# A transformer block with a staircase first stage, x1 added inside the FFN's sum, and row steps given out by length

## The diff under test

It does four things. (1) The first stage becomes one loop of 31 steps; step k does the layer norm of tile k, the transposes of tile k - 1, one of the 16 `up` groups (from step 5), `down` of tile k - 9 and the two halves of `v_tile` k - 15. All x tiles are asked for at the start, Ws2 only behind the fourth of them and the value weights behind the eighth. (2) The normalised x1 is no longer made by ScalarE in a buffer of its own: x1 is loaded straight into the sum's tile Y, and the addition behind the out-projection multiplies it by its inverse deviation. The row that is then missing (output bias and the value bias's part) is added in PSUM by one further matmul over 6 rows per half tile, from `bo6` in SBUF and a constant `sel`. (3) Steps of the row generator yield their length, and a unit takes 1.15 of length (0.75 when blocked) in place of one or two steps; `drain` takes a row step at every fourth fill in place of every third. (4) The reserves in the rate of the fills are 30, 16 and 1 units in place of 26, 12 and 1.

```diff
-        load(0, 4)
         tid = s.dma("gpsimd", "id", ...)
         twr = s.dma("gpsimd", "wr", ...)
+        load(0, 4)
...
-        load(4, 12)
+        load(4, 16)
-        tws2 = s.dma("gpsimd", "ws2", ...)
+        tws2 = s.dma("gpsimd", "ws2", ..., wait=[x_tok[3]])
...
-        ln1(0, 4)
-        up(0)
-        ln1(4, 8)
-        up(1)
...
-        down(0)
-        load(12, 16)
-        ln1(8, 12)
-        up(2)
-        down(1, range(0, 4))
...
-        ln1(12, 16)
-        up(3)
...
-        down(2, range(4, 8))
...
-        down(3, range(8, 12))
-        self.tok_flag1 = self.router(...)
...
-        values(12, 16)
+        UP, DOWN, VAL = 5, 9, 15
+        for k in range(16 + VAL):
+            v = value(k - VAL) if 0 <= k - VAL else iter(())
+            if k < 16:
+                ln1(k)
+            if 0 <= k - 1 < 16:
+                turn(k - 1)
+            if 0 <= k - UP < 16:
+                up((k - UP) // 4, (k - UP) % 4)
+            next(v, None)
+            if 0 <= k - DOWN < 16:
+                down(k - DOWN)
+            next(v, None)
...
@@ post_rows
-        for tt in range(4):
-            i = 4 * b + tt
-            xb = self.xb(tt)
-            t = s.on("scalar", lambda e, xb=xb, i=i: e.activation(
-                xb, xb, AF.Identity, bias=self.nm2[:, i:i + 1], scale=self.rs2[:, i:i + 1]), wait=[tl[tt]])
-            yield 0
-            t = s.on("vector", lambda e, xb=xb: e.tensor_add(xb, xb, gb[:, 0:D]), wait=[t, tgb])
...
+            if b:
+                yield from self.need(("out", b - 1, tt))
+            self.put(("x1", b, tt), s.dma("sync", "y%d" % tt, Y[tt], self.x1_d[128 * i:128 * i + 128, :],
+                                          wait=[self.y_free[tt], self.spill[i]]))
...
-            yield 1
+            yield 1.28
...
@@ post_fill
-            yield from self.need(("xb", b, tt), 1)
+            yield from self.need(("x1", b, tt), 3)
...
+                tm = self.mm(s, ps, self.sel[:, 128 * dh:128 * dh + 128], self.bo6[:, :], False, True,
+                             wait=self.tok_bo6 + [self.tok_sel], inc=True)
...
-                t = s.on("vector", lambda e, yh=yh, ps=ps, xh=xh: e.tensor_add(yh, ps, xh),
-                         wait=[tm, self.tok(("xb", b, tt)), self.y_free[tt]])
+                t = s.on("vector", lambda e, yh=yh, ps=ps, i=i: e.scalar_tensor_tensor(
+                    yh, yh, self.rs2[:, i:i + 1], ps, ALU.mult, ALU.add), wait=[tm, self.tok(("x1", b, tt))])
...
@@ phase_b
-                for _ in range(2 if blocked else 1):
-                    next(rows, None)
+                row_t = min(row_t, 0.6) + (0.75 if blocked else 1.15)
+                while row_t > 0:
+                    got = next(rows, None)
+                    if not got:
+                        break
+                    row_t -= got
...
-                resv = 12 if tb == 0 else (26 if u < 20 else 12 if u < 112 else 1)
+                resv = 12 if tb == 0 else (30 if u < 20 else 16 if u < 100 else 1)
...
@@ drain
-            b = next(rows, None) if not a or count % 3 == 0 else 0
+            b = next(rows, None) if not a or count % 4 == 0 else 0
```

More of the change, by code:

```diff
@@ L117, in declare @@
         self.widea_d = din("widea", [128, WIDE])
+        self.sel_d = din("sel", [6, 256])
         self.ident_d = din("ident", [128, 128])
@@ L127, in declare @@
         self.xn3_d = dint("xn3sp", [128, NDC * T], BF16)
-        self.rowc_d = dint("rowc", [2, D], F32)
+        self.rowc_d = dint("rowc", [1, D], F32)
     def buffers(self, es):
@@ L147, in buffers @@
         self.wr = sb("wr", [128, 72], BF16)
-        self.id = sb("id", [128, 128], BF16)
-        self.sm = sb("sm", [128, 448], F32)
+        self.id = sb("ids", [128, 128], BF16)
+        self.bo6 = sb("bo6", [6, 512], BF16)
+        self.sel = sb("sels", [6, 256], BF16)
+        self.sm = sb("sm", [128, 288], F32)
         self.rt = sb("rt", [128, 480], F32)
@@ L168, in buffers @@
         self.fm = sm[:, 284:286]
-        self.ones = sm[:, 288:416]
+        self.ones = sm[:, 286:287]
         r = self.rt
@@ L214, in ln_stats @@
         s.on("vector", lambda e: e.bn_stats(b[:, 0:6], src[:, 0:512]), wait=list(wait) + [self.bns_done[k]])
-        yield 1
+        yield 0.69
         t = s.on("vector", lambda e: e.bn_stats(b[:, 6:12], src[:, 512:1024]))
@@ L219, in ln_stats @@
         self.t_stats = t
-        yield 1
+        yield 0.9
     def ln_rs(self, s, mv, rs, tmp, wait):
@@ L234, in mm, with router @@
                                                  skip_group_check=True), wait=wait, inc=inc)
-    def router(self, s, wait, bank_wait, k, ps):
+    def router(self, s, wait, k):
         LT3 = self.LT.rearrange("p (t e) -> p t e", e=8)
@@ L264, in router, with router_flag @@
         fm = self.fm[:, k:k + 1]
-        t = v(lambda e: e.tensor_reduce(fm, self.PR, AX.X, ALU.max))
+        return v(lambda e: e.tensor_reduce(fm, self.PR, AX.X, ALU.max))
+    def router_flag(self, s, t, bank_wait, k, ps):
+        fm = self.fm[:, k:k + 1]
         tm = self.mm(s, ps[0:1, 0:1], fm, self.ones[:, 0:1], True, True,
                      wait=[t, self.tok_ones] + list(bank_wait), inc=True)
-        t = s.on("vector", lambda e: e.tensor_copy(self.flag[:, k:k + 1], ps[0:1, 0:1]), wait=[tm])
-        return t
+        return s.on("vector", lambda e: e.tensor_copy(self.flag[:, k:k + 1], ps[0:1, 0:1]), wait=[tm])
     def experts(self, s, xnT, rows_d, after_tile):
@@ L369, in phase_a @@
         self.tok_cols = tcol
-        load(4, 12)
+        load(4, 16)
         tws2 = s.dma("gpsimd", "ws2", sws2.rearrange("p (c f) -> p c f", c=4),
-                     self.Ws2_d.rearrange("(c p) f -> p c f", p=128))
+                     self.Ws2_d.rearrange("(c p) f -> p c f", p=128), wait=[x_tok[3]])
+        self.tok_sel = s.dma("gpsimd", "sel", self.sel[:, :], self.sel_d)
         self.tok_ring = {}
         for k in range(2):
-            self.tok_ring[k] = s.dma("gpsimd", "r%d" % k, as8(self.slot(k)), piece(self.Wv_d, 0, k))
+            self.tok_ring[k] = s.dma("gpsimd", "r%d" % k, as8(self.slot(k)), piece(self.Wv_d, 0, k),
+                                     wait=[x_tok[7]])
         wide = self.Y[:, 0:WIDE]
         twd = s.dma("gpsimd", "wide", wide, self.widea_d)
+        tr1a = s.dma("sync", "ra", self.XT[0:1, :], self.rows_d[1:2, :])
+        tr1b = s.dma("sync", "rb", self.GC[0:1, 0:D], self.rows_d[3:4, :])
         stag = [self.SG[:, 0:D], self.SG[:, D:2 * D]] + [self.EB[:, D * k:D * k + D] for k in range(4)]
@@ L386, in phase_a @@
         spill = [None] * NT
+        x_left = [None] * NT
+        turned = [None] * NT
         bank_free = [None] * 8
@@ L389, in phase_a @@
         th = [None] * 4
-        up_last = [None] * 4
-        st = {"ub": 0, "db": 0, "down": None, "lt": None}
+        st = {"ub": 0, "db": 0}
         tdp = [None]
@@ L404, in rows_of, with ln1, turn @@
             return k, t
[L406 to L426, removed]
+        def ln1(i):
+            c = self.small()
+            turned[i] = rows_of(i, self.mv1[:, 2 * i:2 * i + 2], c[2], c[3], c, [x_tok[i]])
+        def turn(i):
+            k, t = turned[i]
+            bk = 6 + i % 2
+            ps = self.bank(bk).bitcast(BF16)
+            for dc in range(NDC):
+                tm = s.on("tensor", lambda e, dc=dc: e.transpose(
+                    ps[:, 128 * dc:128 * dc + 128], stag[k][:, 128 * dc:128 * dc + 128], self.id[:, :]),
+                    wait=[t, tid, bank_free[bk]] if dc == 0 else (), inc=dc == 7)
+            stag_free[k] = tm
             dst = self.KT[:, :].rearrange("p (c t) -> p c t", c=8)[:, :, 128 * i:128 * i + 128]
-            src = self.bank(bk).bitcast(BF16).rearrange("p (c t) -> p c t", c=8)
+            src = ps.rearrange("p (c t) -> p c t", c=8)
             tr1[i] = s.on("vector", lambda e: e.tensor_copy(dst, src), wait=[tm])
@@ L434, in phase_a, with up @@
         wr = as8(self.wr[:, 0:64])
-        def up(b):
+        def up(b, fc):
             hs = self.AT[:, 2048 * (b % 2):2048 * (b % 2) + 2048]
[L438 to L449, removed]
+            bk = st["ub"] % 2
+            st["ub"] += 1
+            ps = self.bank(bk)
+            for dc in range(NDC):
+                tm = self.mm(s, ps, ws1[:, dc, 128 * fc:128 * fc + 128], self.xnT1(dc, 512 * b, 512),
+                             dc == 0, dc == 7,
+                             wait=[tws, bank_free[bk]] + tr1[4 * b:4 * b + 4] if dc == 0 else (), inc=dc == 7)
+            st["up"] = tm
+            hf = hs[:, 512 * fc:512 * fc + 512]
+            tr = s.on("scalar", lambda e: e.activation(hf, ps, AF.Relu), wait=[tm, hs_free[b % 2]])
+            bank_free[bk] = tr
+            th[b] = s.on("vector", lambda e: e.tensor_mul(hf, hf, hf), wait=[tr])
+            if fc < 3:
+                return
             for tt in range(4):
@@ L454, in up, with down @@
                                  dc == 0, dc == 7, wait=[twr, bank_free[2]] if dc == 0 else (), inc=dc == 7)
```

(155 more changed lines are left out.)

27 lines of the change are left out of this document (4 added, 23 removed).

## The computation

```python
x = x + 0.5 * ffn(layernorm(x))            # x1
x = x + attn_block(layernorm(x))           # x2
x = x + 0.5 * ffn(layernorm(x))            # out

def ffn(xf):                               # 1024 -> 512 -> 1024, and 8 routed experts
    out_shared = sq_relu(xf @ Ws1) @ Ws2
    prob = trunc(top-2 softmax weights of xf @ Wr)    # 0 unless a weight is exactly 1
    return out_shared + sum over experts of prob * expert(xf)

def attn_block(tokens):                    # 16 heads of 64, 2048 x 2048 scores
    S = (q @ k.T - dist_scale * |t - u|) / 8      # first rows masked per head
    x = layernorm(tokens + softmax(S) @ v @ Wo + bo) * ln1_g + ln1_b
    y = relu(x @ W1 + b1) @ W2 + b2        # 1024 -> 4096 -> 1024
    return layernorm(y + x) * ln2_g + ln2_b
```

## The kernel as it stood

| | |
|---|---|
| time, median of 3 runs | 1583.55 us (1581.87 to 1714.4) |
| profiled execution, its own time | 1586.48 us |
| span of the slowest core (core 7; the cores take 1569.9 to 1584.9) | 1584.9 us |
| TensorE (PE) busy | 1333.5 us, 84% |
| ScalarE (ACT) busy | 844.3 us, 53% |
| VectorE (DVE) busy | 801.5 us, 51% |
| PE busy in tenths, first five of 40 slices (39.6 us each) | 3, 5, 7, 6, 8 |
| chain that ended last, share by engine | PE 68%, DVE 10%, ACT 8%, issue 7%, DMA 5% |

### Its profile

How to read it: one execution, slowest core, us unless ns; L and a number is a source line. 1 busy time by engine, 2 the same in 40 slices (tenths; PEclk the granted TensorE clock), 3 DMA queues, 4 the chain that set the end, 5 groups by cost and what they waited for, 6 DMA issues and landing times.

```text
span 1584.9 us, 19355 instructions; the slowest of 8 cores (1569.9 to 1584.9 us)
## 1 busy us (share of the span) xinstructions
PE 1333.5 (84%) x6036; PEld 573.0 (36%) x6036; DVE 801.5 (51%) x1263; ACT 844.3 (53%) x1125; POOL 39.5 (2%) x67
## 2 busy tenths in 40 slices
PE   3576889999967999997889999888899997859965
PEld 1233334444323344442334444333344442324422
DVE  2644514545547534376683435767634367560073
ACT  2445537777654665656557565664665755511211
POOL 1010110000000000000000000000000000000000
PEclk9777999999988999997989999989899997979986
DMA  9641899999962323223543131543513214554432
GB/s 224 151 117 40 176 144 127 131 118 112 114 161 73 133 84 110 83 79 101 189 134 124 59 110 57 166 124 98 181 60 114 97 35 148 186 157 149 160 113 88
DMA packets 115419, 191.23 MB, mean 121 GB/s; under 512 B 55653, under 2 KB 92517, under 8 KB 103786
## 3 DMA queue, kind: packets, MB, share of 16 engines
q1 hardware_dynamic: 86778, 158.41, 31.5%
q0 software_dynamic: 28528, 31.44, 16.7%
HBM read 182.53 MB, written 45.10 MB: 144 GB/s over the span
## 4 chain that ended last, share of the span: by engine, by line
PE 68%; DVE 10%; ACT 8%; issue 7%; DMA 5%; DVEq 0%; ACTq 0%; SPq 0%; POOL 0%; POOLq 0%
PE PS L233 67%; ACT EB L719 3%; DVE sm L214 2%; DVE sm L216 2%; DMA VV<-Ws 2%; DVE EB L725 1%; DMA qsp<-SG 1%; DVE AT L759 1%; DVE Y L873 1%; DMA XT<-x1sp 1%; ACT RT L755 1%; ACT RT L753 1%; DMA HT<-SG 1%; DMA H<-x1sp 1%; DVE SG L843 1%
## 5 line engine op out<-in xcount | busy, mean ns | idle before, releaser
L719 ACT ACTIVATE EB<-PS 128x1024 bf16<-128x1024 f32 x512 | 519.0, 1021 | 341.8 <-PE PS L233 339.5
L725 DVE TENSOR_TENSOR EB<-EB,DP 128x1024 bf16<-128x1024 bf16 x512 | 353.0, 690 | 472.4 <-ACT EB L719 468.3
L233 PE MATMUL PS<-QP,KT 128*128 128x512 bf16 x1024 | 320.4, 396 | 38.2 <-ACT EB L719 36.3
L233 PE MATMUL PS<-EB,VV 128*128 128x512 bf16 x1024 | 316.4, 392 | 40.9 <-DVE EB L725 32.8
L233 PE MATMUL PS<-RG,H 128*128 128x512 bf16 x1280 | 314.3, 386 | 18.1 <-ACT H L955 12.0
L233 PE MATMUL PS<-HT,RG 128*128 128x512 bf16 x1152 | 286.1, 392 | 46.4 <-DMA HT<-SG 42.7
L233 PEld LDWEIGHTS PS<-RG,H 128*128 128x128 bf16 x1280 | 124.6, 99 | 181.6 <-issue 42.5
L233 PEld LDWEIGHTS PS<-HT,RG 128*128 128x128 bf16 x1152 | 115.4, 101 | 195.7 <-issue 70.4
L233 PEld LDWEIGHTS PS<-QP,KT 128*128 128x128 bf16 x1024 | 100.1, 100 | 175.6 <-issue 68.9
L233 PEld LDWEIGHTS PS<-EB,VV 128*128 128x128 bf16 x1024 | 96.3, 99 | 186.0 <-issue 85.0
L955 ACT ACTIVATE H<-PS,sm 128x512 bf16<-128x512 f32 x128 | 87.2, 684 | 81.9 <-PE PS L233 80.3
(11 more groups left out here) (121 smaller groups left out, 859.7 us busy)
## 6 DMA issues: line engine op xcount, KB each, us to landing
RG<-wcW SPq DMA_DIRECT2D x64, 1024.0 KB, 4.9
XT<-x1sp SPq DMA_DIRECT2D x20, 512.0 KB, 6.5
RG<-wcWo SPq DMA_DIRECT2D x8, 1024.0 KB, 7.5
wcW<-W1a POOLq DMA_DIRECT2D x8, 1024.0 KB, 21.3
wcW<-W2a POOLq DMA_DIRECT2D x8, 1024.0 KB, 19.7
RG<-wcS SPq DMA_DIRECT2D x8, 1024.0 KB, 5.8
out<-Y SPq DMA_DIRECT2D x16, 512.0 KB, 4.1
H<-x1sp SPq DMA_DIRECT2D x12, 512.0 KB, 8.1
```

What stands on the lines that cost most here:

```text
L233: return s.on("tensor", lambda e: e.matmul(out, lhsT, rhs, start=first, stop=last, skip_group_check=True), wait=wait, inc=inc)
L719: te = s.on("scalar", lambda e: e.activation(eb, po, AF.Exp, bias=-12.0, scale=1.0), wait=[tm, self.e_free[k], self.tok_consts])
L725: self.tok_p[k] = s.on("vector", lambda e: e.tensor_tensor(eb3, eb3, dp, ALU.mult), wait=[te, self.tok_dp])
```

## A guess before measuring

TensorE was taken to bound the kernel, though waiting where the change acts. The terms summed as 1583.6 - 28 (first stage) - 12 (passage) - 16 (row work) + 7 (matmuls) = 1535 us, between 1508 and 1565.

## Measured

The edit saved 2.2% of the run time.

The changed kernel takes 1546.85 us (median of 4 runs, 1544.68 to 1549.69) where the kernel before took 1582.2 us in the same session of runs (1581.87 to 1583.55): a ratio of 0.9776, 95% interval 0.9755 to 0.9796, so about 35 us are gained. In some runs the cores of one half of the chip show a lower granted clock and the kernel takes longer, so all times from here on are medians of the runs without that. The profiled execution has a span of 1543.1 us on core 3, the slowest.

A forecast was written before the change was run, and what follows sets the result against it.

The forecast's parts named there:

- the passage behind the projections: Between 440 and 480 us, TensorE idle 19 of 40 us; loading x1 into Y takes that out, 12 us saved.
- row work: Rebuilding at other block boundaries and the end, and pairing of row steps: perhaps 4 us in four places, 16 gained.
- new matmuls: 32 further matmuls of 0.22 us, counted as 7 us lost on the path.
- The staircase's term: First stage, ending at about 218 us, was to end at perhaps 185: 20 to 33 us saved, 28 taken.
- overlap at the joints: First stage: overlap between kinds of steps was to cut the summed 197 us to perhaps 185.
- The single steps: First stage after 29 us: four steps of 5 us, seven of 9, five of about 7.5, four of 6.5, six of 3.5.
- the bias row's way through memory: Between 440 and 480 us: named with x1's load and rebuilding for TensorE's 19 idle us; 12 us saved together.
- the end: End of the kernel: the same rebuilding of x1 removed, perhaps 4 us gained, one of four such places.
- The way to the slower side: x1 loads late, fills slip to the end: 15 us lost in each of three blocks, no front gain, 1636 us; slower 0.05.

The follow-up runs named there:

- the staircase alone: The kernel before with only its first stage replaced by the changed kernel's one-loop first stage; 1563.0 us (1561.11 to 1567.52).

## Afterwards

### Why the forecast held, and which terms were too large

The forecast was 1535 us (1508 to 1565): 28 us gained in the first stage, 12 in the passage behind the projections and 16 in row work, less 7 us of new matmuls. Measured were 1546.85 us. The range and the direction held; the sum was 12 us too good. About 8 of these lie in the first stage and about 5 in the passage; the rest came out as summed, in part by chance.

**The main cause of the gain is the staircase, worth more than half of it.** With the old first stage put back, the changed kernel took 1574.9 us against 1554.5 on the same chip, 20.4 us more. In the mean of the eight cores the first of the attention's 512 exponentials starts at 212.4 us in place of 232.6. Layer norms, shared expert and values now share each step, so TensorE runs without a gap from 114 to 150 us, where the order by blocks let it wait for a whole block's layer norms and kept it busy for 21.76 of these 36 us. The Trainium skill says the same in general, in Perfetto Trace Analysis, section Optimization Strategy: where regimes with different limits follow one another, interleaving them may help. The trace agrees for this stage: its matmuls end at 198.2 us in place of 217.6.

**The staircase's term was too large: 28 us forecast, about 20 measured.** The prediction added its steps up to 197 us and then took "with overlap at the joints perhaps 185". The steps were right and the overlap was not there: the last matmul of the stage ends at 198.2 us. The single steps came out near the estimate: about 4.8 us each in place of 5 for the first four, 8.4 in place of 9 for most of those with two layer norms, 84 us in place of 85 for the rest. Within a step the time is a loop in program order. VectorE sums x1 and takes its statistics, ScalarE does two layer norms and then the relu, VectorE squares the result, and only then come the next sums. Moving the square (of the shared expert's hidden values) behind the sums, with the same work, cut five steps from 42.2 to 31.05 us, from 8.4 to 6.2 each, and the kernel took 1536.6 us in another session. So the loop is shown, not only argued. The Trainium skill has the rule in TensorE: Matmul & The Clock Gate, under "Architectural detail: the array is 16× 32×32, not 1× 128×128": the queues of ScalarE and VectorE are strictly first in, first out. The trace agrees: VectorE sat idle for 2.30 us before the square, with sums ready behind it. That the joints between the kinds of steps do not overlap is read from the sum, 197 against 198.2 us, and was not tried by itself.

**The passage behind the projections: 12 us forecast, about 7 measured.** From the 101st to the 129th exponential the eight cores took 51.6 us in the mean and now take 44.4. The forecast read TensorE's idle time, 19 of 40 us, on the slowest core, where the passage was longest (57.6 us; the other cores took 49.3 to 54.9). With the staircase alone the passage stayed at 51.5 us; with x1 loaded straight into the sum as well it was 45.2, and the kernel 12.1 us faster on the same chip, the later blocks included.

The reason was right in kind, but the forecast named the bias row's way through memory first, and that did not count: with the row ready early the kernel took 1583.4 and 1587.2 us and the passage 52.5. What counted was that ScalarE's pass over x1 stood in its queue waiting for the load of x1, with the attention's exponentials behind it. On the slowest core of the kernel before (start us, us, and in brackets the wait):

```profile
460.95 1.24 ACT L819 ACTIVATE H<-H,sm 128x1024 f32<-128x1024 f32 x1 [6.41 <-DMA H<-x1sp]
```

That wait was 3.7 to 9.0 us on the eight cores of the kernel before, and it gives the passage's length core by core: passage less wait is 45.5 to 46.0 us on seven of them (51.2 on the slowest, which had a second stall of 5.0 us). With the row ready early, waits of 5.5 to 8.8 us leave 45.5 on seven cores and 47.3 on one. Without the pass over x1, in the changed kernel, the passage is 44.0 to 45.7 us. Now x1 goes straight into the sum and only VectorE's addition behind the out-projection needs it.

**The row work and the new matmuls: 9 us net forecast, 9.4 measured.** In the mean of the cores the three later blocks gained 11.8 us (896.7 to 884.9), the 32 matmuls included, and the end, for which 4 us of gain were counted, got 2.4 us longer (210.0 to 212.4). So the agreement of the sum is partly chance, and no run gives the matmuls' 7 us by themselves. Of the 11.8 us, x1 in the sum brings 5.7 (895.7 to 890.0, with the old way of giving out row steps), and giving them out by length about 5. The longer end came with x1 in the sum (212.9 us against 210.3 with the staircase alone). On one chip the stretch from the 129th exponential to the end took 1103.0 us with the old way and 1097.8 with the new; the kernel times alone do not settle this, as they come from different sessions.

**The way to the slower side came only in small.** It was feared that x1, now loaded into the tile that the earlier block's output leaves, would come late, and that work would slip to the end. On the slowest core TensorE's wait for the sums at the out-projection is 2.5 us in all from 465 to 1340 us, and the end is the 2.4 us longer.

### What to carry to other kernels

Where engines take instructions in program order, size a software pipeline by its loop through the engines, step by step, and add the steps up without a bonus for overlap; then look for the one instruction that stands in the queue before work that does not need it. A pass on a busy engine that waits for a load holds up all behind it: let the load's data enter at an instruction that waits anyway. Read a stall on all cores before counting on it: the slowest core's passage promised 12 us and the mean gave 7, and the first of its two stalls stood on no other core.

### What the runs showed that was not expected

An earlier start was given back on two cores only, one of them the slowest. With the square moved the first exponential came 13.7 us earlier in the mean (198.7 against 212.4), and the mean span was 11.9 us shorter, but the kernel, which waits for its slowest core, took only 10 us less (1536.6 against 1546.85, in different sessions). On six cores the passage stayed at 44.0 to 45.7 us; on cores 6 and 7 it took 51.6 and 48.2. On core 6, the slowest, TensorE's longest wait for the attention's products was 6.5 us, where the changed kernel had 2.4. There the six small copies of the bias row on the SyncE queue, before the queries' stores, took 18.73 us from the first to the end of the last, against 9.33 on core 3 of the changed kernel. They are hardly the whole cause: they took 17.15 us on one core of the kernel with the old way of giving out row steps, where the longest wait was 2.4 us. The cause stays open.

The granted clock was lower where TensorE had waited. On the slowest core before it was 0.81 and 0.84 in the passage, with 18.7 us of idle time in 40, and on the slowest core after 1.00, with 5.7. The kernel before shows it next to one gap, a wait of 5.01 us that ended at 451.55 us: ahead of it two matmuls took 0.59 us, behind it 1.06.

```profile
445.94 0.59 PE L233 MATMUL PS<-QP,KT 128*128 128x512 bf16 x2
...
452.35 1.06 PE L233 MATMUL PS<-QP,KT 128*128 128x512 bf16 x2
```

So a closed gap also gave back matmul time next to it.
